# Tridiagonalisation step: the new diagonal entry formed behind the new column, the column as one operation with two per-row scalars, the reflector doubled by ScalarE

**Profile.** The page is one execution under the profiler, slowest core; times in us unless marked ns, Lnnn a source line. Parts: engine busy times, 40 slices in busy tenths (PEclk is TensorE's granted clock), DMA queues, the critical chain, the costliest instruction groups (busy, mean ns, idle before and its releaser), DMA issues.

```text
span 643.3 us, 11505 instructions; the slowest of 8 cores (640.2 to 643.3 us)
## 1 busy us (share of the span) xinstructions
PE 415.3 (65%) x2336; PEld 323.3 (50%) x2336; DVE 557.2 (87%) x3566; ACT 323.5 (50%) x1060; POOL 227.2 (35%) x713
## 2 busy tenths in 40 slices
PE   1888877776666554443278581760136999999993
PEld 1666655555444332221167571640034788888861
DVE  2888899999999999999898999999964889999982
ACT  0455454555555555554387571130003677778873
POOL 6444444444444444333334320000001144444443
PEclk9999999999999999999995576555556999999996
DMA  6900000000000000000000000000000001110112
GB/s 92 220 6 1 2 2 1 2 2 2 1 3 1 2 1 2 2 1 2 1 1 2 2 1 0 2 1 1 0 1 1 1 1 32 32 25 23 31 48 61
DMA packets 7110, 9.74 MB, mean 15 GB/s; under 512 B 2317, under 2 KB 2949, under 8 KB 7039
## 3 DMA queue, kind: packets, MB, share of 16 engines
q1 hardware_dynamic: 7039, 9.01, 6.2%
HBM read 5.07 MB, written 3.93 MB: 14 GB/s over the span
## 4 chain that ended last, share of the span: by engine, by line
DVE 42%; PE 27%; POOL 13%; issue 9%; ACT 7%; POOLq 0%; ACTq 0%; DVEq 0%
DVE inv_pivots L555 7%; DVE Qt L559 5%; PE bank L1194 5%; PE bank L1233 5%; POOL A L951 4%; ACT urow_outer L1024 4%; PE bank L1199 4%; DVE refl L383 4%; PE bank L1200 3%; PE bank L1201 3%; POOL mcol L948 3%; POOL refl L955 2%; DVE piv L640 2%; DVE reflect_cols L383 2%; DVE inv_piv L636 2%
## 5 line engine op out<-in xcount | busy, mean ns | idle before, releaser
L1045 ACT ACTIVATE refl<-refl,scale_back 118x1 f32<-118x1 f32 (+58 forms) x118 | 34.7, 294 | 86.1 <-DVE scale_back L477 86.1
L1211 PE MATMUL bank<-ident,mcol 118*118 118x118 f32 (+58 forms) x118 | 38.6, 327 | 47.6 <-POOL mcol L948 46.1
L1233 PE MATMUL bank<-ident,refl 119*119 119x119 f32 (+58 forms) x118 | 38.9, 330 | 46.2 <-POOL refl L955 45.9
L948 POOL TENSOR_SCALAR mcol<-refl 118x1 f32<-118x1 f32 (+58 forms) x118 | 33.6, 284 | 94.5 <-DVE reflect_cols L440 52.8
L555 DVE RECIPROCAL inv_pivots<-Qt 120x14 f32<-120x14 f32 x354 | 60.7, 213 | 0.3
L951 POOL TENSOR_TENSOR A<-A,urow_outer 118x118 f32<-118x118 f32 (+58 forms) x118 | 36.0, 305 | 57.1 <-ACT urow_outer L1024 57.1
L559 DVE TENSOR_TENSOR Qt<-Dl,inv_pivots 120x14 f32<-120x14 f32 x354 | 49.0, 174 | 0.0
L1194 PE MATMUL bank<-refl,reflect_cols 119*119 119x2 f32 (+58 forms) x236 | 42.8, 250 | 7.0 <-DVE reflect_cols L383 2.2
L1024 ACT ACTIVATE urow_outer<-bank,mcol 118x118 f32<-118x118 f32 (+58 forms) x118 | 36.1, 306 | 21.2 <-POOL mcol L948 19.0
L1211 PEld LDWEIGHTS bank<-ident,mcol 118*118 118x118 f32 (+58 forms) x118 | 17.5, 148 | 57.7 <-POOL mcol L948 57.0
L1233 PEld LDWEIGHTS bank<-ident,refl 119*119 119x119 f32 (+58 forms) x118 | 17.7, 150 | 56.3 <-POOL refl L955 56.2
(11 more groups left out here) (421 smaller groups left out, 1519.1 us busy)
## 6 DMA issues: line engine op xcount, KB each, us to landing
x_all<-in_x_dram SPq DMA_DIRECT2D x4, 960.0 KB, 17.8
out_dram<-o SPq DMA_DIRECT2D x16, 240.0 KB, 2.4
w_s<-in_L_gnn_W_dram SPq DMA_DIRECT2D x2, 256.0 KB
b_s<-in_L_gnn_b_dram SPq DMA_DIRECT2D x1, 240.0 KB
wo_s<-in_L_gnn_wo_w_dram SPq DMA_DIRECT2D x1, 60.0 KB
gwb<-in_L_gnn_g_w_dram SPq DMA_DIRECT2D x1, 60.0 KB
phb<-in_L_gnn_ph_w_dram SPq DMA_DIRECT2D x1, 60.0 KB
thb<-in_L_gnn_th_w_dram SPq DMA_DIRECT2D x1, 60.0 KB
```

Source lines behind the costliest of these rows:

```text
L948: pool.tensor_scalar(mcol[0:n, :], refl[0:n, GAP_COL, n - 1:n], -0.5, refl[0:n, D_COL, n - 1:n], ALU.mult, ALU.subtract).then_inc(nm_ready, 1)
L1045: act.activation(refl[0:r, U_BESIDE, r - 1:r], refl[0:r, U_HAT, r - 1:r], ACT.Copy, scale=scale_back[0:r, k + 1:k + 2]).then_inc(beside_re ...
L1211: te.transpose(bank[7][0:n, 0:n], mcol[0:n, :].broadcast_to([n, n]), ident[0:n, 0:n]).then_inc(mrow_done, 1)
L1233: te.transpose(bank[3][0:n, 0:n], refl[0:n, A_COLUMN, n - 2:n - 1].broadcast_to([n, n]), ident[0:n, 0:n]).then_inc(old_diagonal_done, 1)
```

**Timings so far.**

| | us |
|---|---|
| measured time, median of 3 runs | 645.88 (645.63 to 646.29) |
| the profiled execution's own time | 645.03 |
| its span on the slowest core | 643.3 |
| tridiagonalisation in that span, first to last mcol | 18.5 to 305.2 |

**Task.**

```python
def _L0_gnn_ref(features, A, ...):
    degv = A.sum(axis=0) + A.sum(axis=1) - jnp.diagonal(A)
    dinv = degv ** (-0.5)
    Ln = dinv[:, None] * (jnp.diag(degv) - A) * dinv[None, :]      # 120 x 120, symmetric
    _, U = jnp.linalg.eigh(Ln)
    agg = jnp.einsum('vn,bvd->bnd', U, features)
    x = jax.nn.relu(agg @ W1 + b1) @ W2 + b2
    ...                                                            # non-local block: softmax(theta phi), g, wo, batch norm
    return jnp.einsum('nv,bvd->bnd', U, z) + z

h = jnp.maximum(_layernorm(x), 0.0)          # x: 128 x 120 x 512
x = x + _L0_gnn_ref(h, adj, ...)
h = jnp.maximum(_layernorm(x), 0.0)
x = x + jnp.einsum('bnf,nm->bmf', h, adj * adj) + bias
```

**Patch.** The order of VectorE's operations between `share` and the gap changes: the new column (COLUMN_A) and `scale_back` come ahead of the new diagonal entry Db. The new column is written by tensor_scalar with two per-row scalars, share and guard, instead of scalar_tensor_tensor. GAP_COL now holds half the sum of the new and the negated old diagonal, times the reflector, instead of the negated whole, so that GpSimd's mcol is one tensor_tensor subtraction. To make up for it, the second of the six columns behind the dots is minus twice the reflector, written by a new ScalarE activation, which TensorE waits for (twice_ready); VectorE writes one copy of the reflector instead of two. GAP_COL and D_COL change places.

```diff
--- before.py
+++ after.py
@@ -55,7 +55,7 @@
      BN_SHIFTED, Z_SQUARED, Z_INV_NORM, LOW_END, BELOW, CHOSEN, LAMBDA, SMALLEST, MINUS_LAMBDA,
      FIRST_SIGN, FIRST_HEAVIER, HEAVIER_SIGN, SIGN, COLUMNS) = range(23)
     (HALF_SIGN, INV_S, SIGNED_HALF_S, INV_ROOT, ROOT, INV_U1, INV_NORM, V_COL, V_GUARDED, SHARE, GAP, CHANGE) = range(12)
-    GAP_COL, D_COL, U_BESIDE, U_HAT, U_AGAIN, COLUMN_A, A_COLUMN, UNIT, ZERO = range(9)
+    D_COL, GAP_COL, U_BESIDE, U_HAT, U_TWICE, COLUMN_A, A_COLUMN, UNIT, ZERO = range(9)
 
     ctx = ExitStack()
     with ctx:
@@ -253,6 +253,7 @@
         inv_u1_ready = sem("inv_u1_ready")
         guarded = sem("guarded")
         beside_ready = sem("beside_ready")
+        twice_ready = sem("twice_ready")
         scale_ready = sem("scale_ready")
         root_ready = sem("root_ready")
         v_ready = sem("v_ready")
@@ -442,7 +443,7 @@
                 if k:
                     dve.wait_ge(dve_steps, mark['second', k - 1])
                     dve.wait_ge(beside_ready, k)
-                step(ttr(scratch[0:n, 0:4], refl[0:n, GAP_COL:U_HAT + 1, n - 1], dots, change))
+                step(ttr(scratch[0:n, 0:4], refl[0:n, D_COL:U_HAT + 1, n - 1], dots, change))
                 changed = here()
                 dve.wait_ge(dve_steps, signed)
                 step(dve.tensor_tensor(signed_half_s, s_, sign, op=ALU.mult))
@@ -462,23 +463,22 @@
                 dve.reciprocal(reflect_cols[0:n, INV_U1:INV_NORM + 1], u1_norm[0:n, k, :]).then_inc(inv_u1_ready, 1)
 
                 dve.wait_ge(inv_u1_ready, k + 1)
-                dve.tensor_tensor(refl[0:r, U_HAT:U_AGAIN + 1, r - 1], am.broadcast_to([r, 2]), inv_u1[0:r].broadcast_to([r, 2]),
-                                  op=ALU.mult).then_inc(u_ready, 1)
+                dve.tensor_tensor(refl[0:r, U_HAT, r - 1:r], am, inv_u1[0:r], op=ALU.mult).then_inc(u_ready, 1)
                 dve.wait_ge(proj_done, k + 1)
                 step(stt(share, inv_norm, proj[:, 0:1], proj[:, 1:2], ALU.mult, ALU.add))
                 shared = here()
+                dve.wait_ge(guarded, k + 1)
+                dve.wait_ge(u_ready, k + 1)
+                dve.wait_ge(dve_steps, shared)
+                dve.tensor_scalar(refl[0:r, COLUMN_A, r - 1:r], refl[0:r, U_HAT, r - 1:r], share[0:r], guard[0:r], ALU.mult, ALU.add).then_inc(a_ready, 1)
+                dve.tensor_tensor(scale_back[0:n, k + 1:k + 2], inv_norm, root, op=ALU.mult).then_inc(scale_ready, 1)
                 dve.wait_ge(inv_s_ready, k + 1)
                 step(stt(Db[0:n, k + 1:k + 2], inv_s, proj[:, 0:1], root, ALU.mult, ALU.mult))
                 measured = here()
-                dve.wait_ge(guarded, k + 1)
-                dve.wait_ge(u_ready, k + 1)
-                dve.wait_ge(dve_steps, shared)
-                stt(refl[0:r, COLUMN_A, r - 1:r], refl[0:r, U_HAT, r - 1:r], share[0:r], guard[0:r], ALU.mult, ALU.add).then_inc(a_ready, 1)
-                dve.tensor_tensor(scale_back[0:n, k + 1:k + 2], inv_norm, root, op=ALU.mult).then_inc(scale_ready, 1)
 
                 dve.wait_ge(old_diagonal_done, k + 1)
                 dve.wait_ge(dve_steps, measured)
-                step(dve.tensor_scalar(gap_[0:r], Db[0:r, k + 1:k + 2], old_diagonal, -1.0, ALU.add, ALU.mult))
+                step(dve.tensor_scalar(gap_[0:r], Db[0:r, k + 1:k + 2], old_diagonal, 0.5, ALU.add, ALU.mult))
                 halved = here()
                 dve.wait_ge(a_ready, k + 2)
                 dve.wait_ge(scale_ready, k + 1)
@@ -945,8 +945,8 @@
                 n = N - 1 - k
                 if k:
                     pool.wait_ge(dve_steps, mark['second', k - 1])
-                    pool.tensor_scalar(mcol[0:n, :], refl[0:n, GAP_COL, n - 1:n], -0.5, refl[0:n, D_COL, n - 1:n],
-                                       ALU.mult, ALU.subtract).then_inc(nm_ready, 1)
+                    pool.tensor_tensor(out=mcol[0:n, :], in0=refl[0:n, GAP_COL, n - 1:n], in1=refl[0:n, D_COL, n - 1:n],
+                                       op=ALU.subtract).then_inc(nm_ready, 1)
                     pool.wait_ge(urow_outer_ready, k)
                     pool.tensor_tensor(out=A1[0:n, 0:n], in0=A[0:n, 0:n], in1=urow_outer[0:n, 0:n], op=ALU.subtract).then_inc(A1_ready, 1)
                     pool.wait_ge(mrow_outer_ready, k)
@@ -1041,6 +1041,7 @@
                 act.activation(reflect_cols[0:r, V_GUARDED:V_GUARDED + 1], reflect_cols[0:r, V_COL:V_COL + 1], ACT.Identity,
                                scale=-1.0, bias=deltaI[0:r, r - 1:r]).then_inc(guarded, 1)
                 act.wait_ge(u_ready, k + 1)
+                act.activation(refl[0:r, U_TWICE, r - 1:r], refl[0:r, U_HAT, r - 1:r], ACT.Copy, scale=-2.0).then_inc(twice_ready, 1)
                 act.wait_ge(scale_ready, k + 1)
                 act.activation(refl[0:r, U_BESIDE, r - 1:r], refl[0:r, U_HAT, r - 1:r], ACT.Copy,
                                scale=scale_back[0:r, k + 1:k + 2]).then_inc(beside_ready, 1)
@@ -1219,6 +1220,7 @@
                 if k:
                     te.wait_ge(acol_ready, k)
                     te.wait_ge(u_ready, k)
+                    te.wait_ge(twice_ready, k)
                 mm(bank[1][0:n, 0:6], refl[0:n, COLUMN_A, n - 1:n].broadcast_to([n, n]), refl[0:n, U_HAT:ZERO + 1, n - 1]).then_inc(dots_done, 1)
                 if k:
                     te.wait_ge(A_ready, k)
```

**Outcome.** The kernel now needs 2.8% more time.

The kernel after takes 663.57 us (663.51 to 663.74) against 645.75 us of the kernel before in the same comparison: ratio 1.0276, 95% interval 1.0258 to 1.0294. It is 17.8 us slower.

A forecast was written before the change was run, and what follows sets the result against it. It took 118 dependent steps to be bound by the ring through GpSimd at large widths and by VectorE at small ones. Gains of 3 to 4.6 us and 1 us, less 1 us, made about 3 us: 642.8 us, within 638.8 to 647.0 us.

The forecast's parts named there:

- the price of the new order on VectorE: Small widths: diagonal entry behind column and scale makes share to gap 0.62 to 0.73 us instead of 0.54 us.
- where VectorE sets the step: GpSimd closes last while the matrix is large, VectorE alone when small; 1 us won from width 67 to 11.
- VectorE's own ring of waits: Small widths, share to share: the step was to grow from 2.17 us to about 2.25 to 2.36 us.
- those 56 steps: Steps from width 67 to 11: mean 2.31 us before, held at 2.29 us, winning 1 us.
- The last ten steps: The steps after width 11, where VectorE alone sets the step: 1 us lost.
- TensorE gets the column earlier, and its new form has no price: Large widths: the column's operation moves ahead of the diagonal entry, so TensorE gets it 0.1 to 0.2 us earlier.
- the 51 steps from width 118 to 67: Large-matrix steps: plain-subtraction mcol and the earlier column together gain 3 to 4.6 us.
- mcol lost 0.09 us: On the path through GpSimd, mcol as plain subtraction takes 0.19 us instead of 0.28 us, about 0.09 us a step.
- the chain through GpSimd: Large widths: mcol, ScalarE's outer product, GpSimd's subtraction and column, TensorE's transpose, VectorE's gap and diagonal column, mcol; closes last.
- The doubling by ScalarE: ScalarE's doubling starts when the reflector is there, should end before the new column, and costs nothing.
- The strongest way to the other side: Exposed diagonal entry costs 0.2 us in each of the last 66 steps, early steps win only 2 us: 649 us.

**Why the prediction was wrong.**

The forecast was about 3 us gained, 642.8 us in 638.8 to 647.0 us; the kernel became 17.8 us slower (663.57 us).

**The main cause.** The change moved VectorE's operation for the new diagonal entry from ahead of the new column to behind the column and scale_back, just ahead of the gap operation that reads the entry. The entry thereby moved out of a wait that VectorE had anyway, into a place where the gap operation must wait for it. Before, the entry started 0.13 us behind share, the scalar that the column needs (282.26 against 282.13), while the column could not start until 0.33 us behind share. In the kernel after, the column still starts 0.33 us behind share, nothing runs in between, and the gap operation starts 0.31 us behind the entry's start (300.21 against 299.90). From share to gap that makes 0.90 us instead of 0.54 us, start to start: 0.13 us for the entry's place in the queue, 0.18 us for the wait for its result, and 0.05 us for the column's new form. With the gap operation reading an entry written one step earlier, order and operations untouched (this step's entry left out of the gap), it started 0.13 us behind and the kernel took 647.82 us, 15.8 us less. With the order alone changed in the kernel before, it took 666.36 us, 20.5 us more than before; with the order alone put back in the kernel after, 646.12 us, 17.5 us less.

**The three parts add up.** mcol and the doubling alone: 639.97 us, 5.9 us faster than before. The two-scalar column on top of that: 646.12 us, 6.1 us back. The order on top: 663.57 us, 17.5 us more. Sum: -5.9 + 6.1 + 17.5 = 17.7 us, of 17.8 us measured. The parts are not independent everywhere: mcol and the doubling are worth 5.9 us in the old order, and 8.7 us in the new one (666.36 us with the order alone changed, 657.63 us with order, mcol and doubling changed and the column's old form kept).

**Step that failed: the price of the new order on VectorE.** The prediction gave share to gap as 0.62 to 0.73 us, at most 0.19 us more than before; it measured 0.90 us, 0.36 us more. It let the entry start about 0.4 us behind share, and no row of before gave that figure; it starts 0.59 us behind (299.90 - 299.31): the column starts 0.33 us behind share as before, the two-scalar column holds the next operation for 0.19 us, and scale_back for 0.07 us. The first of these could be read in the trace of before, where the column also started 0.33 us behind share, 0.13 us after share's end. For the entry itself (0.21 us) and its hand-over, from its end to the start of the gap operation (0.10 us, 0.31 us together), the lower bound had the entry's duration alone, and the upper bound had room for both. The direction was right; the step at small widths became 2.48 us, 0.31 us more than 2.17 us, where 0.08 to 0.19 us more had been expected.

The Trainium skill, VectorE: DVE Perf Modes, section "The DRAIN you can't avoid", says that the gap between VectorE operations "is a start-to-start gap, **not** a data-visibility fence". The traces agree in this: operations that need nothing of the one ahead of them start 0.07 to 0.19 us behind its start and before its end, so the queue's order alone does not say that a result is there, while the gap operation, which waits for the entry ahead of it, starts 0.31 us behind. The same section reports eight copies that took the same time with a semaphore after each as with one at the end. For these columns of one element per row the measurement differs, and it decides: the entry and the gap operation stand 0.31 us apart with the wait for the result and 0.13 us apart without it.

**Step that failed: where VectorE sets the step.** The prediction expected VectorE's own ring of waits, from share to the next step's share, which the change lengthens, to lose only below width 11 and to win a little between 67 and 11: it held those 56 steps at 2.29 us without a reason, inside the range that it gave for VectorE's own ring. They took 141.7 us (2.53 us each) instead of 129.5 us: 12.2 us lost where 1 us was to be gained. The last ten steps lost 3.4 us instead of 1 us. Without the gap operation's wait the mean step was 0.18 to 0.20 us shorter below width 60 and 0.14 us between 80 and 60, but only 0.06 us between 100 and 80 and 0.01 us above: in the kernel after, VectorE's ring sets the step from about width 80 down. The chain that ended last fits that (VectorE's share from 42% to 56%, GpSimd's from 13% to 5%).

**Step that failed: TensorE gets the column earlier, and its new form has no price.** The prediction had TensorE get the column 0.1 to 0.2 us earlier by the new order, and gave 3 to 4.6 us of gain to the 51 steps from width 118 to 67; those steps lost 2.5 us (137.8 against 135.3 us). The column had hardly stood waiting for the diagonal entry: at widths 67 and 68 it starts 0.35 us behind share before and after, above width 80 it starts 0.05 to 0.06 us sooner on average, and TensorE's matmul with it started 0.05 us sooner behind share (0.68 against 0.73 us). With the old order and the two-scalar column these 51 steps took 135.1 us. The two-scalar column takes 0.26 to 0.28 us at every width; the old operation took up to 0.45 us beside GpSimd's update, but 0.20 to 0.21 us at small widths. With scalar_tensor_tensor in the kernel after the time was 657.63 us, 5.9 us less.

**Steps that held.** mcol lost 0.09 us (0.28 to 0.19 us), and the large widths, where the chain through GpSimd counts, gained by it: with only mcol and the doubling changed, the step at widths 118 to 100 fell by 0.081 us and the kernel by 5.9 us, of which 2.7 us in the 51 steps down to width 67. The doubling by ScalarE ends before the column does (299.61 against 299.90) and costs nothing that shows. In the kernel after this gain is not gone, only outweighed.

The strongest way to the other side that the prediction named, the fully exposed diagonal entry, was the right mechanism, with 0.2 us a step and 649 us where 0.3 us a step and 663.57 us were measured. (It sets its last 66 steps against 151.2 us; mcol's starts at 153.77 and 305.2 give 151.4 us. The difference changes nothing.)

**What to carry to other kernels.**

In an engine's queue of tiny dependent operations, look for the start that is bound by a result still under way: an independent operation standing there is free, and moving it elsewhere costs its place in the queue (0.13 us here) plus, if its reader is next, the wait for its result (0.18 us here). Price such a move from start to start, with the distance between a writer and its waiting reader taken from the trace (0.31 us here, for an operation that lasts 0.21), not by the operation's duration. A change of three parts should be timed in three parts: here one was worth -5.9 us and was buried under +6.1 and +17.5 us.

**What the runs showed of the hardware that was not expected.**

On VectorE, an operation of one element per row that needs the result of the one just ahead of it starts 0.10 us (diagonal entry to gap) to 0.13 us (share to column) after that one's end; one that does not starts 0.07 to 0.19 us after its start, depending on the operation ahead: 0.07 behind tensor_tensor, 0.13 to 0.14 behind scalar_tensor_tensor, 0.19 behind tensor_scalar with two per-row scalars. The last takes 0.26 us at the smallest widths against 0.20 to 0.21 us of a scalar_tensor_tensor that computes the same with guard as a tensor.

A scalar_tensor_tensor that overlaps GpSimd's update of A is sometimes longer. The kernel before at width 110:

```profile
...
40.01 0.45 DVE L383 SCALAR_TENSOR_TENSOR refl<-refl,reflect_cols 110x1 f32<-110x1 f32 x1
40.03 0.41 POOL L957 TENSOR_TENSOR A<-A,mrow_outer 111x111 f32<-111x111 f32 x1
...
```

The column takes 0.45 us and ends within 0.02 us of GpSimd's update; at width 67 it takes 0.32 us and ends with it too (153.06 and 153.05), against 0.21 us at small widths, while the two-scalar tensor_scalar under the same update kept its 0.27 us. No run isolated this.

Why the order costs 0.11 us a step at widths 118 to 100 with the old mcol (2.894 against 2.783 us), 0.08 us with the new one (2.780 against 2.702 us) and 0.055 us with the two-scalar column as well (2.802 against 2.747 us) also stays open.
